# Causal attention in the first stage: one bank for the four diagonal blocks, and loads spread over the tiles

### Which function is being tuned?

```python
a = jnp.einsum('bqhd,bkhd->bhqk', q, k) / Dh ** 0.5
a = jnp.where(mask, a, NEG_INF)          # causal
a = jax.nn.softmax(a, axis=-1)
o = jnp.einsum('bhqk,bkhd->bqhd', a, v)
```

### Which lines change?

The mask and the four heads' diagonal 128x128 blocks now share one bank: one matmul of 512 columns writes the mask four times, and four matmuls of 128 columns are added to it. VectorE reduces that bank to four maxima at once. What lies left of the diagonal block in the tile is a unit of its own, of 128, 256 or 384 columns. The rows of ones come by DMA from a small tile. The first group's loads are issued for three tiles ahead, then one tile for each "t"; the next groups' loads are issued two or one tile for each finished query tile.

```diff
-MAXIMA = [(n, s, b, j) for n, t in enumerate(ORDER) for s in range(SUB) for b in range(t + 1) for j in range(G)]
+MAXIMA = [u for n, t in enumerate(ORDER) for s in range(SUB)
+          for u in [(n, s, b, j) for b in range(t + 1) if b < t or s for j in range(G)] + [(n, s, DIAGONAL)]]
...
+                def load_ones(p):
+                    for j in range(G):
+                        sp.dma_start(kb[p][KROWS:SROWS, j, :].rearrange("r (i n) -> r i n", n=T),
+                                     bc(onesb[:, :], 1, [SROWS - KROWS, NT, T])).then_inc(sem["ones"], 16)
...
-                for i in range(NT):
+                def load_tile(i):
                     load_k(0, i)
                     load_q(i)
                     load_v(0, i)
+                load_tile(0)
+                load_tile(1)
+                sp.wait_ge(sem["ones_b"], 1)
+                load_ones(0)
+                load_tile(2)
                 for st in order:
                     n = st[1]
                     if st[0] == "t":
                         send_rows(n)
+                        if n + 3 < NT:
+                            load_tile(n + 3)
...
                         store(n)
-                        if n == 1 or n % NT == NT - 1 and n // NT + 2 < NG:
-                            for i in range(NT):
-                                load_k(1 if n == 1 else n // NT + 2, i)
-                                load_v(1 if n == 1 else n // NT + 2, i)
+                        if n == 3:
+                            load_ones(1)
+                        for g in range(1, NG):
+                            m = n - (1 if g == 1 else (g - 1) * NT - 1)
+                            for i in ((0, 1), (2, 3), (4, 5), (6,), (7,))[m] if 0 <= m < 5 else ():
+                                load_k(g, i)
+                                load_v(g, i)
...
-                pe.wait_ge(sem["ones"], 2)
...
-                        wide = T if b < t else (s + 1) * P
+                        wide = T if b < t else s * P
...
-                        if b == t:
-                            mm = pe.matmul(ps[:, bank, s * P:wide], k.identb[:, :], k.mask_qk[:, :], start=False, stop=True)
...
+                        pe.matmul(ps[:, bank, :], k.identb[:, :], mask4[:, :, :].rearrange("p j n -> p (j n)"), start=True, stop=False)
+                        for j in range(G):
+                            mm = pe.matmul(ps[:, bank, j * P:(j + 1) * P], qb[0:KROWS, n % QSLOTS, j, s * P:(s + 1) * P],
+                                           kb[g % 2][0:KROWS, j, t * T + s * P:t * T + (s + 1) * P], start=False, stop=(j == G - 1))
...
+                        dve.tensor_reduce(mx[:, n % 2, :, s, 0], ps[:, bank, :].rearrange("p (j n) -> p j n", j=G), AX,
+                                          ALU.max).then_inc(sem["max_used"], 1)
...
-                for p in range(2):
-                    pool.memset(kb[p][KROWS:SROWS, :, :], 1.0).then_inc(sem["ones"], 1)
-                    pool.wait_ge(sem["ones"], p + 1)
+                pool.memset(onesb[:, :], 1.0).then_inc(sem["ones_b"], 1)
+                pool.wait_ge(sem["ones_b"], 1)
```

More of the change, by code:

```diff
@@ L438 @@
 CHUNKS = [(n, c) for n, t in enumerate(ORDER) for c in range(SUB * (t + 1))]
-MAXIMA = [(n, s, b, j) for n, t in enumerate(ORDER) for s in range(SUB) for b in range(t + 1) for j in range(G)]
+DIAGONAL = "d"
+MAXIMA = [u for n, t in enumerate(ORDER) for s in range(SUB)
+          for u in [(n, s, b, j) for b in range(t + 1) if b < t or s for j in range(G)] + [(n, s, DIAGONAL)]]
 CHUNK_NO = {x: i for i, x in enumerate(CHUNKS)}
@@ L520, in attend_order @@
         else:
[L521 to L524, removed]
+            u = MAXIMA[at["m"]]
+            n, s, b = u[:3]
+            if b == DIAGONAL:
+                wide, pe = T, start + 0.235 + G * P / 2400
+            else:
+                wide = T if b < ORDER[n] else s * P
+                pe = start + wide / 2400
             dve = max(dve, pe + HOP) + wide / 960 + 0.065
             m_free.append(dve + RELEASE)
-            if (s, j) == (SUB - 1, G - 1) and diagonal:
+            if (s, b) == (SUB - 1, DIAGONAL):
                 dve += 0.9
                 max_end[n] = dve
-            order.append(("m", n, s, b, j))
+            order.append((DIAGONAL if b == DIAGONAL else "m",) + (u[:2] if b == DIAGONAL else u))
             at["m"] += 1
@@ L538, in attend @@
             [f"rows_in{i}" for i in range(QSLOTS)] + [f"stored{i}" for i in range(OSLOTS)] + \
-            ["scores", "probs", "cut", "summed", "max_ps", "max_used", "neg_max", "turned", "out_sb", "dve", "ones"]
+            ["scores", "probs", "cut", "summed", "max_ps", "max_used", "neg_max", "turned", "out_sb", "dve", "ones", "ones_b", "mask"]
     order = attend_order()
-    ring = [st for st in order if st[0] in "mt"]
+    ring = [st for st in order if st[0] in ("m", "t", DIAGONAL)]
     ring_no = {u: i for i, u in enumerate(ring)}
+    tile_units = {}
+    for u in ring:
+        if u[0] != "t":
+            tile_units.setdefault(u[1], u)
     cut_no = {q: i for i, q in enumerate(CUT)}
@@ L555, in attend @@
         pb = sb("pb", [P, PSLOTS, G, T])
-        mx = sb("mx", [P, 2, G, SUB, NT])
+        mx = sb("mx", [P, 2, G, SUB, 2 + NT - 1])
+        mask4 = sb("mask4", [P, G, P], BF16)
         nm = sb("nm", [P, G, SUB])
@@ L560, in attend @@
         ob = sb("ob", [P, OSLOTS, T])
+        onesb = sb("onesb", [SROWS - KROWS, T], BF16)
         def uses(n, slots):
@@ L628, in ring_bank @@
                     return RING + i % MSLOTS
-                seen_k, seen_v = set(), set()
+                seen_k, seen_v, masked = set(), set(), set()
                 def keys_here(g, i):
@@ L642, in _ @@
                         s, b, j = st[2:]
-                        if (s, b, j) == (0, 0, 0):
+                        if st == tile_units[n]:
                             pe.wait_ge(q_in[n % QSLOTS], 96 * uses(n, QSLOTS))
                         keys_here(g, b)
-                        wide = T if b < t else (s + 1) * P
+                        wide = T if b < t else s * P
                         bank = ring_bank(st)
-                        mm = pe.matmul(ps[:, bank, 0:wide], qb[0:KROWS, n % QSLOTS, j, s * P:(s + 1) * P],
-                                       kb[g % 2][0:KROWS, j, b * T:b * T + wide], start=True, stop=(b < t))
-                        if b == t:
-                            mm = pe.matmul(ps[:, bank, s * P:wide], k.identb[:, :], k.mask_qk[:, :], start=False, stop=True)
+                        pe.matmul(ps[:, bank, 0:wide], qb[0:KROWS, n % QSLOTS, j, s * P:(s + 1) * P],
+                                  kb[g % 2][0:KROWS, j, b * T:b * T + wide], start=True, stop=True).then_inc(sem["max_ps"], 1)
+                    elif st[0] == DIAGONAL:
+                        s = st[2]
+                        if st == tile_units[n]:
+                            pe.wait_ge(q_in[n % QSLOTS], 96 * uses(n, QSLOTS))
+                        keys_here(g, t)
+                        if not masked:
+                            pe.wait_ge(sem["mask"], G)
+                            masked.add(True)
+                        bank = ring_bank(st)
+                        pe.matmul(ps[:, bank, :], k.identb[:, :], mask4[:, :, :].rearrange("p j n -> p (j n)"), start=True, stop=False)
+                        for j in range(G):
+                            mm = pe.matmul(ps[:, bank, j * P:(j + 1) * P], qb[0:KROWS, n % QSLOTS, j, s * P:(s + 1) * P],
+                                           kb[g % 2][0:KROWS, j, t * T + s * P:t * T + (s + 1) * P], start=False, stop=(j == G - 1))
                         mm.then_inc(sem["max_ps"], 1)
@@ L665, in _ @@
                             pe.wait_ge(rows_in[n % QSLOTS], 64 * uses(n, QSLOTS))
+                            if n in (0, NT):
+                                pe.wait_ge(sem["ones"], 16 * G * (n // NT + 1))
                         keys_here(g, c // SUB)
@@ L709, in _ @@
                 ch = Chain(dve, sem["dve"])
+                for j in range(G):
+                    dve.tensor_copy(mask4[:, j, :], k.mask_qk[:, :]).then_inc(sem["mask"], 1)
+                ch.link(dve.memset(mx[:, :, :, 0, 1], MASKED))
                 for i, u in enumerate(ring):
@@ L716, in _ @@
                         s, b, j = u[2:]
-                        wide = T if b < t else (s + 1) * P
-                        dve.tensor_reduce(mx[:, n % 2, j, s, b:b + 1], ps[:, bank, 0:wide], AX, ALU.max).then_inc(sem["max_used"], 1)
-                        if (s, b, j) == (SUB - 1, t, G - 1):
+                        wide = T if b < t else s * P
+                        at = 2 + b if b < t else 1
+                        dve.tensor_reduce(mx[:, n % 2, j, s, at:at + 1], ps[:, bank, 0:wide], AX, ALU.max).then_inc(sem["max_used"], 1)
+                    elif u[0] == DIAGONAL:
+                        s = u[2]
+                        dve.tensor_reduce(mx[:, n % 2, :, s, 0], ps[:, bank, :].rearrange("p (j n) -> p j n", j=G), AX,
```

(4 more changed lines are left out.)

### What does the profiler show before the change?

How to read it: one execution, slowest core, us unless ns; L and a number is a source line. 1 busy time by engine, 2 the same in 40 slices (tenths; PEclk the granted TensorE clock), 3 DMA queues, 4 the chain that set the end, 5 groups by cost and what they waited for, 6 DMA issues and landing times. The chain is left out here.

```text
span 2675.6 us, 38108 instructions
## 1 busy us (share of the span) xinstructions
PE 2385.9 (89%) x13660; PEld 1028.4 (38%) x13660; DVE 1897.8 (71%) x4137; ACT 1440.2 (54%) x2836; POOL 307.9 (12%) x407
## 2 busy tenths in 40 slices
PE   5754599999999999999999999996588989799898
PEld 3321233333333333333333333321344444466455
DVE  3325599999988888999988889830354555588676
ACT  1321356666777777677777777775111111477454
POOL 3233000000000000100000000001111111100353
PEclk9876799999999999999999999998799999899899
DMA  3444400000120000400000000001101010000001
GB/s 99 162 172 115 89 11 11 11 11 11 33 58 11 11 13 19 114 26 21 11 11 1 11 5 6 5 9 56 47 24 47 24 39 8 1 2 1 1 25 40
DMA packets 93531, 91.71 MB, mean 34 GB/s; under 512 B 10400, under 2 KB 80816, under 8 KB 93360
## 3 DMA queue, kind: packets, MB, share of 16 engines
q1 hardware_dynamic: 93360, 89.48, 11.4%
HBM read 55.37 MB, written 33.82 MB: 33 GB/s over the span
## 5 line engine op out<-in xcount | busy, mean ns | idle before, releaser
L718 DVE TENSOR_REDUCE mx<-ps 128x1 f32<-128x512 f32 (+3 forms) x2304 | 1305.8, 636 | 233.8 <-PE ps L651 133.9
L700 ACT ACTIVATE pb<-ps 128x512 f32<-128x512 f32 (+3 forms) x2304 | 1087.1, 589 | 554.0 <-PE ps L669 552.0
L669 PE MATMUL ps<-qb,kb 98*128 98x512 bf16 (+3 forms) x2304 | 803.2, 367 | 51.0 <-DMA qb<-cr 38.7
L648 PE MATMUL ps<-kb,qb 96*128 96x512 bf16 (+3 forms) x2304 | 790.0, 368 | 49.8 <-POOL kb L739 39.5
L684 PE MATMUL ps<-pb,vb 128*32 128x512 f32 (+2 forms) x4608 | 516.0, 565 | 1.1 <-POOL pb L745 1.1
L669 PEld LDWEIGHTS ps<-qb,kb 98*128 98x128 bf16 x2304 | 217.9, 97 | 440.7 <-ACT pb L700 226.6
L648 PEld LDWEIGHTS ps<-kb,qb 96*128 96x128 bf16 x2304 | 220.0, 98 | 387.3 <-DVE mx L718 215.4
L745 POOL TENSOR_SCALAR_AFFINE_SELECT pb<-pb 128x512 f32<-128x512 f32 x128 | 81.3, 635 | 1552.8 <-ACT pb L700 1552.7
L875 PE MATMUL ps<-w_e,xt_c 128*128 128x512 f32 x512 | 237.6, 612 | 21.9 <-ACT xt_c L989 21.9
L684 PEld LDWEIGHTS ps<-pb,vb 128*32 128x32 f32 x4608 | 120.4, 109 | 232.4 <-issue 134.3
L875 PEld LDWEIGHTS ps<-w_e,xt_c 128*128 128x128 f32 x512 | 96.4, 195 | 136.4 <-issue 105.3
(11 more groups left out here) (252 smaller groups left out, 1806.2 us busy)
## 6 DMA issues: line engine op xcount, KB each, us to landing
kb<-k_parts SPq DMA_DIRECT2D x192, 64.0 KB, 3.1
qb<-q_parts SPq DMA_DIRECT2D x192, 64.0 KB, 2.5
v_ones<-v_a SPq DMA_DIRECT2D x8, 1024.0 KB, 6.9
vb<-v_ones SPq DMA_DIRECT2D x32, 256.0 KB, 3.7
attn_sums<-ob SPq DMA_DIRECT2D x32, 256.0 KB, 2.1
q_parts<-part SPq DMA_DIRECT2D x24, 256.0 KB, 2.5
k_parts<-part SPq DMA_DIRECT2D x24, 256.0 KB, 4.8
x_a<-in_L_attn_x SPq DMA_DIRECT2D x8, 512.0 KB, 4.7
```

The costliest lines, as they stand in the source:

```text
L648: mm = pe.matmul(ps[:, bank, 0:wide], qb[0:KROWS, n % QSLOTS, j, s * P:(s + 1) * P], kb[g % 2][0:KROWS, j, b * T:b * T + wide], start=True ...
L669: pe.matmul(ps[:, u % SSLOTS, o:T], kb[g % 2][0:SROWS, j, c * P:(c + 1) * P], qb[0:SROWS, n % QSLOTS, j, o:T], start=True, stop=True).then ...
L700: act.activation(pb[:, q % PSLOTS, j, o:T], ps[:, u % SSLOTS, o:T], ACT.Exp).then_inc(sem["probs"], 1)
L718: dve.tensor_reduce(mx[:, n % 2, j, s, b:b + 1], ps[:, bank, 0:wide], AX, ALU.max).then_inc(sem["max_used"], 1)
```

### How long did it take before?

| what | value |
|---|---|
| median of 3 runs | 2673.46 us (2671.28 to 2676.38) |
| the profiled execution | 2677.28 us, span 2675.6 us |
| TensorE, VectorE, ScalarE busy over the span | 89%, 71%, 54% |
| TensorE busy from 700 to 1000 us | 300.00 of 300.00 us, granted clock 1.00 |
| TensorE busy from 300 to 320 us | 0.00 of 20.00 us, granted clock 0.50 |
| first and last slices of the attention stage on the page | about 190 and 1860 us |

### Faster or slower?

The kernel now needs 1.7% less time.

The changed kernel takes 2627.5 us as a median of 4 runs (2622.54 to 2630.52), against 2672.89 us before: 45.4 us less, ratio 0.9827 (95% interval 0.9807 to 0.9846). Its profiled execution takes 2625.34 us, with a span of 2623.6 us.

What follows compares the result with a forecast made beforehand. TensorE was taken to bound most of the attention stage, SyncE's queue and the memset of ones its head. Rows leaving 29 us and 21 us earlier gave 50 us less: 2624 us, between 2608 and 2638.

Steps and rivals of the forecast that it cites:

- The diagonal bank: Through most of the attention stage: little change, since diagonal columns, the number of matmuls and VectorE's reductions stay the same.
- The feared case: Narrow products into one bank: 512 cost 224 ns instead of 53 ns, 88 us more, 2711 us; slower overall 0.02.
- The first rows: Stage's head: sent rows leave SyncE's queue at about 212.4 instead of 241.2 us, 29 us less.
- The memset: Stage's head: the memset of ones binds with SyncE's queue, releasing TensorE at 218.50 us; no separate gain given.
- The sum: First sent rows: three tiles and the ones go ahead in SyncE's queue, 3 x 6.3 + 2.6 = 21.5 us.
- The second stop: TensorE's 26.45 us stop for sent rows: two tiles ahead instead of eight, 21 us less, some 5 us left.
- Later waits for rows and what the clock gives back: Later spread loads may each hold rows a few us; fewer stops at half clock give about as much back.

### Why was the prediction right, and which term was mis-sized?

The measured time, 2627.5 us, lies 3.5 us above the 2624 us forecast and inside the range of 2608 to 2638 us. The main cause of the 45.4 us is SyncE's one queue of DMA issues at the head of the attention stage: the rows with the maxima, for which TensorE waits, no longer stand behind long bursts of loads. TensorE's stop ahead of the first second-pass scores fell from 12.02 to 1.59 us, and the next from 26.45 to 3.00 us. TensorE also starts 19.9 us sooner after the stage's first load, since it no longer waits for the memset of the ones; this gains nothing by itself, but part of the gain at the first scores needs it. With the changes of the loads alone and the old diagonal the kernel took 2625.49 us; with the shared diagonal bank alone it took 2669.31 us, against 2671.21 us before (ratio 0.9993, interval 0.998 to 1.0006).

- **The diagonal bank was said to move little, since columns, matmuls and reductions add up to the same.** Right: with it alone the ratio was 0.9993. The feared case, narrow products that don't overlap for 88 us more, did not come: each is recorded with 218 ns, but four leave TensorE within 0.22 us, 55 ns each. The Trainium skill, "TensorE: Matmul & The Clock Gate", section "Wait — 56ns, not 53.3ns?", has 55.6 ns from start to start for 128 columns at the full clock; this trace agrees.
- **The first rows were said to leave 21.5 us after the stage's first load, 29 us earlier.** Right: 21.5 us (191.48 to 212.94), and the first second-pass scores start at 216.51 us instead of 244.87, 28.4 us earlier. With the first group's eight tiles put ahead of the rows again, the kernel took 2660.15 us and the stop there was 32.47 us, so this is the larger part of the gain.
- **The memset was named beside the queue as what binds the head of the stage.** Both did, one behind the other, and the queue held the rows longer. With the ones by DMA and nothing else changed, TensorE started at 200.21 us instead of 218.50, and the kernel took 2676.55 us, 0.2% more: the stop for the first rows grew from 12.02 to 34.74 us. With the memset kept and the queue free, some 12 of the 28.4 us could have been gained, by an estimate from the traces: the maxima of the kernel before were ready to be sent at 229.37 us, and the changed kernel's scores start 3.57 us after the issue of the rows, so at 232.9 us instead of 244.87. No run tried this.
- **The maxima were taken to be ready when the queue reaches them.** The sum counted only SyncE's issues and said nothing of this. It held, but narrowly: in the changed kernel the maxima were ready at 211.46 us and their rows left at 212.94, so that a still shorter queue would have gained no more than 1.5 us there.
- **The second stop was said to lose 21 us.** It lost 23.5 us (26.45 to 3.00), close, and a little more than put.
- **Later waits for rows and what the clock gives back were said to cancel.** This is the term that was mis-sized. A new stop of 7.80 us came at 373 us, where the ones of the second buffer and two tiles of the next group, 9.4 us of issues, stand ahead of the rows. No give-back by the clock shows in the sum: with the loads alone 46.1 us fewer stops made the stage 45.8 us shorter. The mean granted clock from 300 to 400 us did rise, from 0.82 to 0.91, but that mean holds the idle time too: in the kernel before, 20 us of that stretch were idle at 0.50. TensorE's busy time times the share of the full clock not granted, added up over slices of 1 us from 180 to 500 us, even rose from 16.3 to 22.7 us. In sum, 28.4 + 23.5 - 7.8 = 44.1 us, beside the 45.4 us measured, where the forecast had 50.

One issue in the queue takes little: the first 104 of the kernel before took 50.3 us (190.89 to 241.20), 0.48 us each, while a load of keys lands 3.1 us after its issue. The Trainium skill, "DMA: Bandwidth & Descriptors", section "Issuing engines are not separate DMA queues", calls the time to initiate a DMA usually small relative to the DMA itself. One by one the trace agrees; summed over a burst of 56 or 104 issues in one queue, they were most of what TensorE waited for. Of the stop of 26.45 us in the kernel before, which began at 296.93 us, 21.1 us passed before the rows were issued at 318.01.

### What carries over to other kernels?

Where one engine issues all DMAs in program order, count the issues ahead of the first small transfer that the bottleneck waits for, at the time that the queue's rows show for one (0.48 us here): spread the bulk, and put a burst just behind a needed transfer rather than ahead of it. When a row names a wait (here 39.50 us for a memset), look for the next wait on the same path before counting it as a gain; removing the memset's wait alone gave nothing back, and with it kept the shorter queue would have given less. In the stretch in which TensorE is busy nearly all the time (700 to 1600 us here), arranging the same columns otherwise neither gave nor took anything that the times show: with the shared bank alone the ratio was 0.9993.

### What was not expected of the hardware?

- An issue costs about the same for quite different transfers: 0.43 us for one of 256 KB of values, 0.48 us (2.85 us for six) for 64 KB of keys, 0.60 us (2.42 us for four) for 2 KB of sent rows, and 0.63 us at the median for the ones. What is small in bytes is not cheap in this queue.
- Beside a GpSimd memset of 27.56 us, four VectorE copies of 128x128 were recorded with 13.6 to 13.8 us each and ended with it (in the kernel with the shared diagonal alone); with a memset of 0.52 us in its place (in the changed kernel) they took 0.18 to 0.53 us each. No run here shows why.
- The stages behind the attention, the same in all six kernels, took between 812.8 us (changed) and 822.4 us (before) from the last copy of sums to the end of the span in the profiled executions. So the two spans differ by 52.0 us where the medians differ by 45.4, and a gain inside one stage is read better from that stage's own rows.
